# Two attention stages: order and parting of GpSimd's head loads, and the way V's rows are made

## What was changed

GpSimd now splits head e+1's maxima and sends their row ahead of the loads. The loads are parted into `max_stack` and `exp_stack`, each with its own semaphore; the maxima's half is loaded four heads ahead, the other three. V's bias becomes a product of 33 rows that ends the accumulation, and ScalarE writes V, two tiles at a time. The V rows of the last two chunks are made among maxima 4 to 11 of the first heads.

```diff
-EARLY = 6
+EARLY = 4
@@ VectorE, once, for both stages
+            for i, L in enumerate(HEADED):
+                bias = rows[:, ROW[HEADS[L]["bv"]], :]
+                nc.vector.tensor_copy(vbias_r[:, i], bias[0:33]).then_inc(S["v_bias"], 1)
+                dve.wait_ge(S["v_bias"], 2 * i + 1)
+                nc.vector.tensor_tensor(vbias_r[32:33, i], bias[32:33], vbias_r[32:33, i].bitcast(F32), ALU.subtract
+                                        ).then_inc(S["v_bias"], 1)
@@ pe_qkv
-                for p in range(2):
-                    if d:
-                        pe.wait_ge(*at("v", L, 2 * (d - 1) + p + 1))
-                    for q in range(2):
-                        for k in range(CC):
-                            last = product(PS[:, 2 + p, q * D:(q + 1) * D],
-                                           h_tile(SITE[L], k, CT * d + 2 * p + q), qkv_w(L, 2, k),
-                                           k == 0, k == CC - 1)
-                    last.then_inc(S["vp"], 1)
-                    if d == NC - 1:
-                        pe_max(pe, L, 2 * CC + p)
+                if d < NC - 2:
+                    for n in range(CT * d, CT * d + CT):
+                        pe_value_rows(pe, L, n)
+
+        def pe_value_rows(pe, L, n):
+            d, p, q = n // CT, n % CT // 2, n % 2
+            if d and q == 0:
+                pe.wait_ge(*at("v", L, 2 * (d - 1) + p + 1))
...
+            dst = PS[:, 2 + p, q * D:(q + 1) * D]
+            for k in range(CC):
+                product(dst, h_tile(SITE[L], k, n), qkv_w(L, 2, k), k == 0, False)
+            last = nc.tensor.matmul(dst, sel_r[:, :], vbias_r[:, HEADED.index(L)], start=False, stop=True)
+            if q:
+                last.then_inc(S["vp"], 1)
@@ stack
-        def stack(pool, L, e):
+        def max_stack(pool, L, e):
...
             if e >= LDS:
+                pool.wait_ge(*at("max_scores", L, TT * (e - LDS + 1)))
+            stack_rows(pool, L, e, 0, S[f"max_stack_{s}"])
+
+        def exp_stack(pool, L, e):
+            if e >= LDS:
                 pool.wait_ge(*at("ring_full", L, RING_AT[TT * (e - LDS) + TT - 1, 1] + 1))
+            stack_rows(pool, L, e, GROUP, S[f"exp_stack_{e % LDS}"])
+
+        def stack_rows(pool, L, e, g, done):
             for qk, dst in ((0, QS_r), (1, KS_r)):
-                for g in (0, GROUP):
...
+                pool.dma_start(dst[g:g + PARTS * HD, e % LDS, :], PQK[qk, e].rearrange("d s t -> (d s) t")
+                               ).then_inc(done, 16)
+                pool.dma_start(dst[g + PARTS * HD:g + STACK * HD, e % LDS, :], PQK[qk, e, :, qk, :]
+                               ).then_inc(done, 16)
@@ pool_qkv, l1
-                for e in range(LDS):
-                    stack(pool, L, e)
+                for e in range(2):
+                    max_stack(pool, L, e)
+                for e in range(2):
+                    exp_stack(pool, L, e)
+            for e in range(2, LDS):
+                max_stack(pool, L, e)
+                exp_stack(pool, L, e)
@@ ScalarE writes V; VectorE's L1080 to L1090 go
+        def act_values(act, L, d):
+            b = d // CPB
+            for p in range(2):
+                k = (CT * d + 2 * p) % TT
+                act.wait_ge(*at("vp", L, 2 * d + p + 1))
+                nc.scalar.copy(Vh[:, b * H:(b + 1) * H, :, k:k + 2].rearrange("p h d k -> p k (h d)"),
+                               bank(2 + p).rearrange("p (k n) -> p k n", k=2)).then_inc(S["v"], 1)
@@ pe_heads
             for g in range(EARLY, LEAD):
+                n = CT * (NC - 2) + g - EARLY
+                if n < NT:
+                    pe_value_rows(pe, L, n)
                 pe_max(pe, L, g)
...
                 if t == 0:
+                    pe.wait_ge(*at(f"exp_stack_{e % LDS}", L, 16 * HEADS[L]["loads"] * (e // LDS + 1)))
@@ pool_heads
             for e in range(NH):
-                if LDS <= e + 3 < NH:
-                    stack(pool, L, e + 3)
                 if e + 1 < NH:
                     split_max(e + 1)
                     max_row(e + 1)
+                if LDS <= e + 3 < NH:
+                    exp_stack(pool, L, e + 3)
+                if LDS <= e + 4 < NH:
+                    max_stack(pool, L, e + 4)
```

More of the change, by code:

```diff
@@ L140, in build @@
             COUNTS[f"max_row_{i}"] = (HEADED, 16 * (NH // LDS))
-            COUNTS[f"stack_{i}"] = (HEADED, 16 * 8 * (NH // LDS))
+            COUNTS[f"max_stack_{i}"] = COUNTS[f"exp_stack_{i}"] = (HEADED, 16 * 4 * (NH // LDS))
         for i in range(2):
@@ L163, in build @@
         wM, wM_r = sb_r("wM", [P, 8, CC * D])
+        rows, rows_r = sb_r("rows", [P, len(ROWS), D])
+        sel, sel_r = sb_r("sel", [33, P])
         cols = sb("cols", [P, NCOL])
-        rows = sb("rows", [P, len(ROWS), D])
         ident = sb("ident", [P, P])
@@ L193, in build @@
         Q4 = NT * D
+        vbias_r = rows_r[0:33, ROW["bq0"]:ROW["bv0"] + 1, :]
         condW = (wM[:, :, :].rearrange("p a b -> p (a b)").rearrange("p (k n) -> p k n", k=CC),
@@ L575, in dve_cond @@
             nc.vector.memset(zeros8[:, :], 0.0)
+            nc.vector.memset(sel[:, :], 0.0).then_inc(S["sel"], 1)
+            dve.wait_ge(S["sel"], 1)
+            for q in (0, 32):
+                nc.vector.memset(sel[q:q + 1, :], 1.0).then_inc(S["sel"], 1)
+            dve.wait_ge(S["sel"], 3)
+            nc.vector.tensor_copy(sel_r[:, :], sel[:, :]).then_inc(S["sel"], 1)
             nc.vector.memset(Vc[:, :, :, :], 1.0).then_inc(S["consts"], 1)
@@ L853, in build @@
         HEADS = {
-            "l1": dict(w=wB, col=COL_L1, bv="bv1", scale=1.0, rope=False, loads=8, rsum=1.0 / 16.0),
-            "l3": dict(w=wB, col=COL_L3, bv="bv3", scale=HD ** -0.5, rope=True, loads=9, rsum=1.0),
+            "l1": dict(w=wB, col=COL_L1, bv="bv1", scale=1.0, rope=False, loads=4, rsum=1.0 / 16.0),
+            "l3": dict(w=wB, col=COL_L3, bv="bv3", scale=HD ** -0.5, rope=True, loads=5, rsum=1.0),
         }
@@ L892, in pe_qkv @@
                         pe_max(pe, L, j)
-                for p in range(2):
-                    if d:
-                        pe.wait_ge(*at("v", L, 2 * (d - 1) + p + 1))
-                    for q in range(2):
-                        for k in range(CC):
-                            last = product(PS[:, 2 + p, q * D:(q + 1) * D],
-                                           h_tile(SITE[L], k, CT * d + 2 * p + q), qkv_w(L, 2, k),
-                                           k == 0, k == CC - 1)
-                    last.then_inc(S["vp"], 1)
-                    if d == NC - 1:
-                        pe_max(pe, L, 2 * CC + p)
+                if d < NC - 2:
[5 more added lines that the diff above has]
+                pe.wait_ge(*at("v", L, 2 * (d - 1) + p + 1))
+            if n == 0:
+                pe.wait_ge(S["sel"], 4)
+                pe.wait_ge(S["v_bias"], 2 * len(HEADED))
+            dst = PS[:, 2 + p, q * D:(q + 1) * D]
[4 more added lines that the diff above has]
+                last.then_inc(S["vp"], 1)
         PIECE_READ = {"l1": "qk_low", "l3": "qk_used"}
@@ L919, in pe_max_ready @@
             if t == 0:
-                pe.wait_ge(*at(f"stack_{e % LDS}", L, 16 * HEADS[L]["loads"] * (e // LDS + 1)))
+                pe.wait_ge(*at(f"max_stack_{e % LDS}", L, 16 * HEADS[L]["loads"] * (e // LDS + 1)))
             if g == 0:
@@ L1019, in stack @@
             if e >= LDS:
+                pool.wait_ge(*at("max_scores", L, TT * (e - LDS + 1)))
+            stack_rows(pool, L, e, 0, S[f"max_stack_{s}"])
+        def exp_stack(pool, L, e):
+            if e >= LDS:
                 pool.wait_ge(*at("ring_full", L, RING_AT[TT * (e - LDS) + TT - 1, 1] + 1))
+            stack_rows(pool, L, e, GROUP, S[f"exp_stack_{e % LDS}"])
+        def stack_rows(pool, L, e, g, done):
             for qk, dst in ((0, QS_r), (1, KS_r)):
-                for g in (0, GROUP):
[L1024 to L1027, removed]
+                pool.dma_start(dst[g:g + PARTS * HD, e % LDS, :], PQK[qk, e].rearrange("d s t -> (d s) t")
+                               ).then_inc(done, 16)
+                pool.dma_start(dst[g + PARTS * HD:g + STACK * HD, e % LDS, :], PQK[qk, e, :, qk, :]
+                               ).then_inc(done, 16)
             if L == "l3":
-                pool.dma_start(KS_r[ROW_MASK::GROUP, s, :], MD[e:e + 1, :].to_broadcast([2, T])
-                               ).then_inc(S[f"stack_{s}"], 16)
+                pool.dma_start(KS_r[g + ROW_MASK:g + MAX_ROWS, e % LDS, :], MD[e:e + 1, :]).then_inc(done, 16)
         def pool_qkv(pool, L, prepare=None):
@@ L1045, in pool_qkv @@
                         if c == NC - 1 and i % 2 == 0:
-                            stack(pool, L, i // 2 % 2)
+                            max_stack(pool, L, i // 2 % 2)
                 if c == 1:
@@ L1052, in pool_qkv @@
                     if i % 2 == 0:
-                        stack(pool, L, 2 + i // 2 % 2)
+                        exp_stack(pool, L, i // 2 % 2)
             else:
```

(10 more changed lines are left out.)

## The program it belongs to

```python
qkv = h @ W + bias                                   # 256 -> 3 x 256, V with a bias row bv
energy = einsum('bhqd,bhkd->bhqk', q, k)             # l3: rotary q, k, scaled, masked
out = einsum('bhqk,bhkd->bhqd', softmax(energy), v)
```

## Where the time went without the edit

| | |
|---|---|
| median of 3 runs | 1484.27 us (1475.84 to 1488.26) |
| profiled execution: own time / span | 1478.42 us / 1476.6 us |
| busy share of the span | TensorE 91%, VectorE 70%, ScalarE 58%, GpSimd 42% |
| granted TensorE clock, mean | 0.931 |
| row maxima, VectorE L1094 | 512 of 1224 ns, 624.4 us busy |
| loads of heads, GpSimd L1024 and L1026 | 256 of 503 ns, 256 of 491 ns |
| TensorE's weight load L1137 waiting for the split L1230 | 36.9 us in 52 waits, longest 2.9 |
| chain that ended last, by engine | TensorE 67%, GpSimd 10%, VectorE 9% |

### Profiler output for the unedited kernel

How to read it: one execution, slowest core, us unless ns; L and a number is a source line. 1 busy time by engine, 2 the same in 40 slices (tenths; PEclk the granted TensorE clock), 3 DMA queues, 4 the chain that set the end, 5 groups by cost and what they waited for, 6 DMA issues and landing times.

```text
span 1476.6 us, 24634 instructions
## 1 busy us (share of the span) xinstructions
PE 1347.6 (91%) x9496; PEld 801.1 (54%) x9496; DVE 1040.7 (70%) x1333; ACT 849.1 (58%) x1585; POOL 622.4 (42%) x967
## 2 busy tenths in 40 slices
PE   6977899999999998698996999989999999999898
PEld 5876733443443345565654898743434333335698
DVE  6656577997997977736553565889989989963532
ACT  3425437887886884232332662338878878856442
POOL 3544615543443534521225343837545445434120
PEclk9889967998997998899998999979999999969999
DMA  7010723543443421100000002534334434311101
GB/s 265 1 4 14 237 93 78 145 121 80 111 113 90 111 52 50 62 0 1 1 1 29 1 1 94 184 101 104 88 83 100 102 104 122 101 34 31 44 15 44
DMA packets 76279, 111.11 MB, mean 75 GB/s; under 512 B 20500, under 2 KB 49942, under 8 KB 75766
## 3 DMA queue, kind: packets, MB, share of 16 engines
q0 software_dynamic: 30944, 51.42, 14.7%
q1 hardware_dynamic: 44500, 57.29, 12.2%
q10 hardware_dynamic: 720, 0.83, 0.2%
HBM read 77.09 MB, written 27.66 MB: 71 GB/s over the span
## 4 chain that ended last, share of the span: by engine, by line
PE 67%; POOL 10%; DVE 9%; issue 3%; DMA 2%; ACT 2%; SPq 0%; POOLq 0%
PE PS L931 19%; PE PS L1147 17%; PE PS L436 7%; PE PS L438 7%; PE PS L437 7%; POOL arena_r L1026 4%; POOL arena_r L1024 3%; PE PS L435 3%; PE PS L1437 2%; DVE nmx L1094 1%; PE PS L1130 1%; PE PS L1137 1%; PE PS L1479 1%; POOL arena_r L1029 1%; DVE stats L310 1%
## 5 line engine op out<-in xcount | busy, mean ns | idle before, releaser
L1094 DVE TENSOR_REDUCE nmx<-PS 128x1 f32<-128x1024 f32 x512 | 624.4, 1224 | 96.5 <-PE PS L931 80.7
L1206 ACT ACTIVATE arena<-PS 128x512 f32<-128x512 f32 x1024 | 555.9, 595 | 165.2 <-PE PS L1130 165.2
L931 PE MATMUL PS<-arena_r 49*128 49x512 f32 x1024 | 401.9, 476 | 9.3 <-DVE nmx L1094 7.0
L1130 PE MATMUL PS<-arena_r 51*128 51x512 f32 x1024 | 397.8, 470 | 0.0
L1147 PE MATMUL PS<-arena,Vc 128*32 128x256 f32 x4096 | 363.2, 429 | 2.4
L931 PEld LDWEIGHTS PS<-arena_r 49*128 49x128 f32 x1024 | 165.0, 199 | 227.1 <-issue 201.5
L1024 POOL DMA_DIRECT2D arena_r<-pqk x256 | 128.8, 503 | 222.9 <-PE PS L1130 218.7
L1147 PEld LDWEIGHTS PS<-arena,Vc 128*32 128x32 f32 x4096 | 114.6, 149 | 186.7 <-ACT arena L1206 131.5
L1130 PEld LDWEIGHTS PS<-arena_r 51*128 51x128 f32 x1024 | 162.6, 196 | 10.6 <-ACT arena L1206 9.1
L1026 POOL DMA_DIRECT2D arena_r<-pqk x256 | 125.7, 491 | 1.6 <-issue 1.6
L415 POOL TENSOR_TENSOR hT_r<-hT,hT_r 128x512 fp32r<-128x512 f32 x48 | 63.2, 1322 | 140.1 <-ACT hT_r L407 139.2
(11 more groups left out here) (189 smaller groups left out, 2183.0 us busy)
## 6 DMA issues: line engine op xcount, KB each, us to landing
arena_r<-pqk POOLq DMA_DIRECT2D x256, 128.0 KB, 2.9
pqk<-arena_r SPq DMA_DIRECT2D x32, 512.0 KB, 3.9
arena_r<-pqk POOLq DMA_DIRECT2D x256, 64.0 KB, 2.9
od<-OE SPq DMA_DIRECT2D x64, 128.0 KB
Vc<-arena SPq DMA_DIRECT2D x64, 64.0 KB, 3.3
aux<-od SPq DMA_DIRECT2D x16, 256.0 KB
aux<-rd SPq DMA_DIRECT2D x16, 256.0 KB
X<-in_x SPq DMA_DIRECT2D x4, 512.0 KB, 6.6
```

The source lines that it names most:

```text
L931: last = nc.tensor.matmul(bank(max_bank(g) + half), QS_r[0:MAX_ROWS, s, t * P:(t + 1) * P], KS_r[0:MAX_ROWS, s, half * CW:(half + 1) * CW] ...
L1094: nc.vector.tensor_reduce(nmx[:, g // TT % 4, g % TT:g % TT + 1], bank2(max_bank(g)), AX.X, ALU.max, negate=True).then_inc(S["max_used"], 1)
L1130: nc.tensor.matmul(bank(b), KS_r[rows_, s, t * P:(t + 1) * P], QS_r[rows_, s, half * CW:(half + 1) * CW], start=True, stop=True).then_inc( ...
L1206: nc.scalar.activation(PT[:, u % 4, half * CW:(half + 1) * CW], bank(item % RING), ACT.Exp, scale=HEADS[L]["scale"]).then_inc(S["ring_used ...
```

## Timing with the edit

The kernel now needs 1.4% less time.

The changed kernel takes 1463.91 us, median of 4 executions (1455.16 to 1468.38), beside 1480.72 us before (1475.84 to 1488.26): a ratio of 0.9862, 95% interval 0.9814 to 0.991. The profiled execution, the longest of the four, took 1468.38 us; its span is 1466.4 us, the granted clock 0.943 (before 0.931).

What follows compares the result with a forecast made beforehand. In mid-stage VectorE's maxima and TensorE's matmuls were taken to run in step, 72 tiles in 93 us with VectorE busy for 87. The terms 10 + 14 + 8 + 6 = 38 us took 1484 to 1446 us, range 1418 to 1473.

Steps and rivals of the forecast that it cites:

- The split behind the loads: In the heads: with the split ahead of GpSimd's loads, 0.2 us won for each of some 50 heads, 10 us.
- Half of the 28 us of dips: Some six half-clock dips over both stages, 28 us, where GpSimd is late and TensorE runs dry; half goes, 14 us.
- the split's place is what counts: In the heads, the split waits behind GpSimd's loads; the change puts it first, credited 10 us; no separate size given.
- The starts, 8 us from VectorE's V rows and 2 us earlier loads, 6 us from the clock: At stage starts: VectorE loses V rows, maxima's loads come 2 us earlier, 8 us over both; sooner full clock, 6 us.
- falling into waits: The bias products and ScalarE's eight copies a stage were to fall into waits; no cost was entered for them.
- The 6 us from the clock: At both stages' starts: V's products fill TensorE's waits between maxima, so full clock comes sooner, 6 us.
- The strongest way to the other side: V's products hold back VectorE's first maxima, half clock lasts 20 us longer in both stages, dips stay: 1500 us; no chance.

## Looking back

### Why the prediction was right, and where it was not

The forecast was 1446 us, 38 us less than 1484; the kernel took 1463.9 beside 1480.7, 17 us less. The direction and the main mechanism held; the start of the stages was forecast with the wrong sign. That the time lies inside the forecast range is in part luck: in the profiled executions the heads gained 33.9 us where 24 were forecast, and the starts lost 17.4 us where 14 were to be won.

**Main cause.** The change is faster because TensorE is less often at half clock: 168 us of the profiled execution, where it was 206. The loads are parted by what each half has to wait for, so GpSimd splits a head's maxima in time, and TensorE no longer runs dry on it. Before, it waited seven times inside the heads for 1.0 to 2.5 us for the split. The five waits of 1.67 us or more were each followed by a stretch at half clock, the two of 1.0 us were not. After, the five are gone and the two of 1.0 us are left, in this trace with half clock behind both.

The same traces show what made the split late. Four of the five times GpSimd's row of load issues paused in its middle, for 1.5 to 2.2 us, where the program has no wait; three of the pauses waited for nothing that the profile shows either. The fifth time the row began late, behind a wait of 6.27 us for TensorE. Before:

```profile
333.88 0.49 POOL L1024 DMA_DIRECT2D arena_r<-pqk  x1 [2.03 <-issue]
...
336.37 0.28 PE L1137 MATMUL PS<-ident,msplit 128*16 128x128 f32 x1 [1.83 <-POOL msplit L1230]
```

Four such pauses, of 1.35 to 2.00 us, come after the change as well. But the split now has time to spare: behind the pause it still waits 1.36 us for VectorE, and TensorE doesn't wait at all.

```profile
444.97 0.49 POOL L1057 DMA_DIRECT2D arena_r<-pqk  x1 [2.00 <-issue]
...
449.22 0.20 POOL L1268 TENSOR_TENSOR msplit<-nmx,zeros 128x8 fp32r<-128x8 f32 x1 [1.36 <-DVE nmx L1131]
```

On one chip the granted clock of the executions was 0.920 in the median before and 0.941 after. At 13.1 us for a hundredth, measured on 25 executions of the kernel before, that is an estimated 27 us; the medians differ by 24.5 us (1492.8 and 1468.3). At the same granted clock the two kernels take the same time within a few us: 1465.3 and 1467.9 us before at 0.941 and 0.942, 1465.5 to 1468.7 after at 0.941 to 0.943.

**Where the rest of the gain went.** GpSimd's part alone took 1444.25 us (1441.78 to 1454.33) where the kernel before took 1485.35: its heads are 46.8 us shorter, and at the same clock it is still 11 to 15 us shorter. The part on V gives the latter back. In l1 the first exponential came 9.2 us later than before, and 7.4 of these came with the part on V. In l3 it came 8.2 us later, but there 5.7 came with GpSimd's part alone: at the start of l3 the change itself puts 20 load issues in one row right ahead of the first split, as it avoids inside the heads, and in the changed kernel TensorE waits 2.84 us for that split. What this costs in time was not tried.

Point by point:

- **The split behind the loads, 0.2 us for each of 50 heads, 10 us.** Too large. In an undisturbed stretch of l1, 72 tiles took 93 us both before and after: the 0.28 us a head was not the wait for the split but stays with it gone. (TensorE's turn itself takes 0.28 us; that this is the difference was not tried.) In l3, where a head has one load more, TensorE did wait for the split, 0.14 to 0.39 us in 24 heads, and undisturbed heads went from 10.7 to 10.4 us. Some 5 us, not 10.
- **Half of the 28 us of dips.** Right in its mechanism and somewhat small. The trace has five stretches at half clock inside the heads, not six; they cost some 35 us, and the two that are left some 15. So 20 us went, where 14 were credited. Of the 33.9 us by which the heads got shorter, another 6 come from the first heads of the stages, where the half clock of the start ends sooner or later from one execution of a kernel to the next.
- **That the split's place is what counts.** Not shown so. With the order changed alone the kernel took 1476.6 us where it took 1485.4 without, not told apart: the loads came late and the maxima waited for them 49 times, 40.5 us of weight loads. With the loads parted and put ahead of the split again it took 1467.2 us, as the whole change. The parting is the active piece: the maxima's half stops waiting for the exponentials of a head.
- **The starts, 8 us from VectorE's V rows and 2 us earlier loads, 6 us from the clock.** This step failed. The forecast had put the bias products and ScalarE's copies at nothing, as falling into waits. A V tile took TensorE 1.22 us with its bias product and 0.72 without. In ScalarE's program order two copies of 1.15 and 1.11 us and the waits ahead of them stood before its next normalisation, which began 5.5 us behind the last Q and K copy instead of 0.6. Until the last chunk of l1 was modulated the two cost 7.5 us. With VectorE writing V it was 3.8 us less, and with the bias also added by VectorE another 4.3, down to 31.7 us, the level of before (32.3). Moving ScalarE's copies behind that normalisation gained 0.8 us only. In time at the same granted clock the bias product is what counts: without it the kernel is 7 us shorter with ScalarE writing V and 8 us with VectorE, while the change of writer alone is worth 1 us. The 6 us from the clock cannot be told: the first three heads of l1 took 45.3 us before, and 35.6 and 43.7 in two traces of the changed kernel.
- **The strongest way to the other side,** half clock while V's products stand among the maxima, did occur in one execution: with ScalarE's copies moved back, a maximum with its V tile took 2.94 us at half clock, where it took 1.69 us at full. It cost some 10 us at the start of l1, not the 20 us in both stages that the forecast had named, and the dips did go with GpSimd's part.

The Trainium skill bears on the bias product: its page "TensorEngine Tiling (Array Packing)", section "Key Properties", says that a change of tiling mode drains TensorE. Whether a product of 33 rows among products of 128 is such a change no run here shows. The starts would fit it: the product of 33 rows starts 0.21 us behind one of 128 rows, and that of 128 rows 0.31 us behind it, where two of 128 rows are 0.12 us apart.

What stays open: the late place of the last V rows. At the same clock the kernel that has it beside GpSimd's part, and nothing else of the part on V, is 6 us longer than GpSimd's part alone, though its start of l1 is no longer; and taking the late place back out of the whole change gained only 2 us. The 4.1 us between the stages, too, was not followed up.

### What to carry to other kernels

When a queue's burst of loads stands ahead of a small step that others wait for, part the loads by what they have to wait for before moving the step: the part that waits for little then leaves early, and nothing in the loop becomes late. Then look for the same burst ahead of the same step at the stage's start, where this change put one. Before handing an engine work that "falls into its waits", look at what stands behind it in its program order, not at its busy share. Where executions of a kernel differ by several per cent, set them against the granted clock first, and compare two kernels at the same clock.

### What the runs showed of the hardware

Most of the spread of a kernel on one core went with the granted clock: 25 executions of the kernel before, on one chip, lay between 1456.47 and 1510.38 us, with mean clocks from 0.948 down to 0.907. TensorE's waits of 1.67 to 2.51 us inside the heads of the kernel before were each followed by 3 to 27 us at half clock (1.2 GHz). Behind its waits of 1.0 us, half clock came at times and at times didn't: behind neither of two before, behind both of them in one trace of the changed kernel, behind neither in another.

A row of GpSimd's load issues of 0.49 us each sometimes pauses by itself: 2.03, 2.23 and 1.60 us before, 2.00, 1.77, 1.50 and 1.35 us after, with nothing in the profile that it waited for.

The two waits that are left inside the heads after the change were not from GpSimd's order, and they are the two of 1.0 us that stood there before. Two GpSimd instructions of 8 columns took 1.10 and 1.07 us, where they take 0.20 elsewhere, while VectorE worked on two SBUF operands (L1380). In the timeline of the changed kernel, the split (L1268, L1271) ends only as VectorE's pair does, and TensorE's products with V (L1184) then run at half clock, 1.09 us instead of 0.67:

```profile
490.84 2.36 DVE L1380 TENSOR_TENSOR aux<-aux 128x1024 f32<-128x1024 f32 x2
...
490.97 0.67 PE L1184 MATMUL PS<-arena,Vc 128*32 128x256 f32 x8
491.01 1.10 POOL L1268 TENSOR_TENSOR msplit<-nmx,zeros 128x8 fp32r<-128x8 f32 x1 [3.36 <-DVE nmx L1131]
...
492.19 1.07 POOL L1271 TENSOR_TENSOR msplit<-nmx,msplit 128x8 fp32r<-128x8 f32 x1
...
493.31 0.28 PE L1174 MATMUL PS<-ident,msplit 128*16 128x128 f32 x1 [1.01 <-POOL msplit L1271]
...
495.22 1.09 PE L1184 MATMUL PS<-arena,Vc 128*32 128x256 f32 x8
```

The Trainium skill, page "SBUF — State Buffer", section "Who interferes with whom", says that a VectorE instruction with two SBUF inputs contends with a GpSimd instruction that reads SBUF, over a port pair that is an exclusive lock. The trace agrees: 0.20 us alone, 1.10 us beside L1380.
